# Expert stage written as a pipeline over its four groups, and the weighing of V moved between two exponential tiles

### What does this kernel compute?

```python
def _L1_ffn_ref(x, w_router, w_fc, w_proj):
    logits = jnp.einsum('bsd,ed->bse', jax.lax.stop_gradient(x), w_router)
    weights = jax.nn.softmax(logits, axis=-1)
    indices = jnp.argmax(weights, axis=-1)
    onehot = jax.nn.one_hot(indices, NUM_EXPERTS, dtype=x.dtype)
    h = jnp.einsum('bsd,ehd->bseh', x, w_fc)
    h = jnp.where(h >= 0, h, 0.5 * h)
    h = h * h
    out = jnp.einsum('bseh,edh,bse->bsd', h, w_proj, onehot)
    return out
...
x = x + 0.5 * _L0_ffn_ref(...)     # six attention and feed-forward layers, windows of 32
x = x + _L0_attn_ref(...)          # linear attention
x = x + 0.5 * _L0_ffn_ref(...)
x = x + 0.5 * _L1_ffn_ref(_layernorm(x, axis=-1), L1_ffn_w_router, L1_ffn_w_fc, L1_ffn_w_proj)
x = x + _L1_attn_ref(_layernorm(x, axis=-1), L1_attn_w_q, ...)
x = x + 0.5 * _L1_ffn_ref(_layernorm(x, axis=-1), L1_ffn_w_router, L1_ffn_w_fc, L1_ffn_w_proj)
```

### What does the change do?

The loop over the four groups is written out. The stages of a group become functions, and TensorE issues the routing of the next group and its widening between the choice, the spreading and the narrowing of the present one; VectorE and ScalarE get matching orders. The normalized group, its transpose, the squared hidden and the gated hidden get two buffers each. The square is now taken before the gate (the gate is 0 or 1), so that gating on VectorE is the last step ahead of narrowing. The copy of the turned one-hot choice goes from VectorE to ScalarE. In the attention stage, weighing V moves from behind the two tiles of scores by key to between them. Removed lines are those of the kernel above and are left out of the diff.

```diff
@@ -914,73 +914,137 @@
                 dve.tensor_tensor(xs, xs, bias[:, 0, :].unsqueeze(1).broadcast_to([P, TPB, D]), ALU.add)
...
+        ex_y = [stage8[:, 4 * i:4 * i + 4, :] for i in range(2)]
+        ex_yT = [yT8[:, 4 * i:4 * i + 4, :] for i in range(2)]
+        ex_l = flat(kT[:, :, :, :]).rearrange("p (m t) -> p m t", m=4)
+        ex_h2 = [flat(buf[:, :, :, :, :]).rearrange("p (m t) -> p m t", m=4) for buf in (turn1, sq)]
+        ex_g2 = [flat(turn2[:, :, :, :, :]).rearrange("p (m t) -> p m t", m=4),
+                 flat(qkr[:, :, :]).rearrange("p (m t) -> p m t", m=4)]
+        EG = TILES // 4
         def experts_pe(pe, c):
...
+            def route(j):
+                n = EG * c + j + 1
                 pe.wait_ge(sem("ex_normed"), 4 * n)
                 for i in range(4):
...
+                    mm = pe.transpose(bank[0][:, P * i:P * i + P], ex_y[n % 2][:, i, :], ident[:, :])
                 mm.then_inc(sem("ex_turned"), 1)
                 pe.wait_ge(sem("ex_yT"), n)
                 for i in range(4):
...
+                    mm = pe.matmul(bank[1][:, NE * i:NE * i + NE], ex_yT[n % 2][:, i, :], wrT[:, :], start=True,
+                                   stop=True)
                 mm.then_inc(sem("ex_logits"), 1)
...
+            def widen(j, m):
+                n = EG * c + j + 1
+                k = 4 * (n - 1) + m
+                if k >= 2:
+                    pe.wait_ge(sem("ex_leaky"), k - 1)
+                pe.matmul(bank[3 + m % 2][:, :], wT[:, 8 + m, :], ex_yT[n % 2].rearrange("p a b -> p (a b)"),
+                          start=True, stop=True).then_inc(sem("ex_fc"), 1)
+            def choose(j):
+                n = EG * c + j + 1
                 pe.wait_ge(sem("ex_onehot"), n)
                 for i in range(4):
                     mm = pe.transpose(bank[2][0:NE, P * i:P * i + P], onehot[:, i, :], ident[:, :])
                 mm.then_inc(sem("ex_onehot_turned"), 1)
                 pe.wait_ge(sem("ex_onehotT"), n)
+            def spread(j, m):
+                n = EG * c + j + 1
+                k = 4 * (n - 1) + m
+                if k >= 2:
+                    pe.wait_ge(sem("ex_gated"), k - 1)
+                pe.matmul(bank[5 + m % 2][:, :], selb[:, m, :], onehotT[:, :, :].rearrange("p a b -> p (a b)"),
+                          start=True, stop=True).then_inc(sem("ex_gate"), 1)
+            def narrow(j):
+                n = EG * c + j + 1
+                if n > 1:
+                    pe.wait_ge(sem("ex_added"), n - 1)
                 for m in range(4):
...
+                    pe.wait_ge(sem("ex_gated"), 4 * (n - 1) + m + 1)
                     for i in range(4):
...
+                        mm = pe.matmul(bank[7][:, P * i:P * i + P], ex_g2[n % 2][:, m, P * i:P * i + P],
                                        wT[:, 12 + m, :], start=(m == 0 and i == 0), stop=(m == 3),
                                        skip_group_check=True)
                 mm.then_inc(sem("ex_out"), 1)
+            route(0)
+            for m in range(4):
+                widen(0, m)
+            for j in range(EG):
+                more = j + 1 < EG
+                if more:
+                    route(j + 1)
+                choose(j)
+                for m in (0, 2):
+                    spread(j, m)
+                    spread(j, m + 1)
+                    if more:
+                        widen(j + 1, m)
+                        widen(j + 1, m + 1)
+                narrow(j)
         def experts_act(act, c):
...
+            def keep(j):
+                n = EG * c + j + 1
                 act.wait_ge(sem("ex_turned"), n)
...
+                act.activation(ex_yT[n % 2], bank[0][:, :].rearrange("p (a b) -> p a b", a=4), ACT.Copy).then_inc(
                     sem("ex_yT"), 1)
+            def halve(j, m):
+                n = EG * c + j + 1
+                k = 4 * (n - 1) + m
+                act.wait_ge(sem("ex_fc"), k + 1)
+                if k >= 4:
+                    act.wait_ge(sem("ex_squared"), k - 3)
+                act.activation(ex_l[:, m, :], bank[3 + m % 2][:, :], ACT.Copy, scale=0.5).then_inc(
+                    sem("ex_halved"), 1)
+            def square(j):
+                n = EG * c + j + 1
                 for m in range(4):
...
+                    if m % 2 == 0:
+                        halve(j, m)
+                        halve(j, m + 1)
+                    act.wait_ge(sem("ex_leaky"), 4 * (n - 1) + m + 1)
+                    if n > 2:
+                        act.wait_ge(sem("ex_gated"), 4 * (n - 3) + m + 1)
+                    act.activation(ex_h2[n % 2][:, m, :], ex_l[:, m, :], ACT.Square).then_inc(sem("ex_squared"), 1)
+            keep(0)
+            square(0)
+            for j in range(EG):
+                n = EG * c + j + 1
+                if j + 1 < EG:
+                    keep(j + 1)
+                act.wait_ge(sem("ex_onehot_turned"), n)
+                if n > 1:
+                    act.wait_ge(sem("ex_gate"), 4 * (n - 1))
+                act.activation(onehotT[:, :, :], bank[2][0:NE, :].rearrange("p (a b) -> p a b", a=4),
+                               ACT.Copy).then_inc(sem("ex_onehotT"), 1)
+                if j + 1 < EG:
+                    square(j + 1)
         def experts_dve(dve, c):
...
+            def norm(j):
+                n = EG * c + j + 1
+                if n > 2:
+                    dve.wait_ge(sem("ex_turned"), n - 2)
                 for i in range(4):
...
+                    t = 4 * j + i
+                    dve.tensor_scalar(ex_y[n % 2][:, i, :], X[:, slot(t), :], mva[:, t, 0:1], rstda[:, t:t + 1],
+                                      ALU.subtract, ALU.mult).then_inc(sem("ex_normed"), 1)
+            def rank(j):
+                n = EG * c + j + 1
                 logits = bank[1][:, 0:4 * NE].rearrange("p (a e) -> p a e", e=NE)
                 dve.wait_ge(sem("ex_logits"), n)
+                if n > 1:
+                    dve.wait_ge(sem("ex_onehot"), n - 1)
+                    dve.wait_ge(sem("ex_onehot_turned"), n - 1)
                 dve.tensor_reduce(lmax[:, :], logits, AX.X, ALU.max).then_inc(sem("ex_lmax"), 1)
                 dve.wait_ge(sem("ex_lmax"), n)
                 dve.tensor_tensor(cand[:, :, :], logits, bc(lmax[:, :], NE), ALU.is_ge).then_inc(
@@ -994,22 +1058,46 @@
                 dve.wait_ge(sem("ex_first"), n)
                 dve.tensor_tensor(onehot[:, :, :], cand[:, :, :], bc(lmax[:, :], NE), ALU.is_equal).then_inc(
                     sem("ex_onehot"), 1)
...
+            def leak(j, m):
+                n = EG * c + j + 1
+                k = 4 * (n - 1) + m
+                dve.wait_ge(sem("ex_halved"), k + 1)
+                dve.tensor_tensor(ex_l[:, m, :], bank[3 + m % 2][:, :], ex_l[:, m, :], ALU.max).then_inc(
+                    sem("ex_leaky"), 1)
+            def gate(j, m):
+                n = EG * c + j + 1
+                k = 4 * (n - 1) + m
+                dve.wait_ge(sem("ex_squared"), k + 1)
+                dve.wait_ge(sem("ex_gate"), k + 1)
+                if n > 2:
+                    dve.wait_ge(sem("ex_out"), n - 2)
+                dve.tensor_tensor(ex_g2[n % 2][:, m, :], bank[5 + m % 2][:, :], ex_h2[n % 2][:, m, :],
+                                  ALU.mult).then_inc(sem("ex_gated"), 1)
+            norm(0)
+            norm(1)
+            rank(0)
+            for m in range(4):
+                leak(0, m)
+            for j in range(EG):
+                n = EG * c + j + 1
+                more = j + 1 < EG
+                if more:
+                    rank(j + 1)
+                for m in (0, 2):
+                    gate(j, m)
+                    gate(j, m + 1)
+                    if more:
+                        leak(j + 1, m)
+                        leak(j + 1, m + 1)
+                if j + 2 < EG:
+                    norm(j + 2)
                 dve.wait_ge(sem("ex_out"), n)
...
+                xs = X[:, slot(4 * j):slot(4 * j) + 4, :]
                 dve.scalar_tensor_tensor(xs, bank[7][:, :].rearrange("p (a b) -> p a b", a=4), 0.5, xs,
...
+                                         ALU.mult, ALU.add).then_inc(sem("ex_added"), 1)
@@ -1174,10 +1262,13 @@
                     turn_max(max_section(j))
                 if out_section(j) is not None:
                     turn_out(out_section(j))
...
+                tiles = exp_tiles(j)
+                for v in tiles[0:1]:
                     scores_by_key(v)
                 if weighed(j) is not None:
                     weigh(weighed(j))
+                for v in tiles[1:2]:
+                    scores_by_key(v)
             pe.wait_ge(sem("at_o"), SECTIONS)
             for i in range(4):
                 for j in range(4):
```

More of the change, by code:

```diff
@@ L914, in linear_dve @@
                 dve.tensor_tensor(xs, xs, bias[:, 0, :].unsqueeze(1).broadcast_to([P, TPB, D]), ALU.add)
[L917 to L921, removed]
+        ex_y = [stage8[:, 4 * i:4 * i + 4, :] for i in range(2)]
```

(45 more changed lines are left out.)

### What does the profiler show before the change?

The page is one execution under the profiler, slowest core; times in us unless marked ns, Lnnn a source line. Parts: engine busy times, 40 slices in busy tenths (PEclk is TensorE's granted clock), DMA queues, the critical chain, the costliest instruction groups (busy, mean ns, idle before and its releaser), DMA issues.

```text
span 4337.7 us, 161987 instructions
## 1 busy us (share of the span) xinstructions
PE 4006.5 (92%) x70897; PEld 2563.2 (59%) x70897; DVE 3070.5 (71%) x5228; ACT 2752.8 (63%) x4932; POOL 2741.4 (63%) x3746
## 2 busy tenths in 40 slices
PE   5999999999999999589999999999999976999985
PEld 3666666666666666356666666666666654333333
DVE  6777777777777776577777777777777744577744
ACT  3767677777767676167777767676777742366652
POOL 5877787777777776388777777777777750000000
PEclk8999999999999999799999999999999987599997
DMA  3000000000000000000000000000000000000000
GB/s 85 5 5 25 10 25 5 10 25 9 5 25 10 25 5 10 21 4 10 25 5 9 25 10 5 25 10 25 5 10 5 5 3 0 0 1 1 1 1 10
DMA packets 75304, 53.56 MB, mean 12 GB/s; under 512 B 48472, under 2 KB 71400, under 8 KB 72944
## 3 DMA queue, kind: packets, MB, share of 16 engines
q1 hardware_dynamic: 74608, 43.28, 3.6%
HBM read 35.93 MB, written 1.05 MB: 9 GB/s over the span
## 4 chain that ended last, share of the span: by engine, by line
PE 75%; DVE 13%; ACT 4%; issue 4%; POOL 3%; DVEq 0%; SPq 0%; POOLq 0%; DMA 0%; ACTq 0%
PE psum L339 12%; PE psum L404 8%; PE psum L350 8%; PE psum L361 8%; PE psum L423 7%; PE psum L386 5%; DVE turn L635 4%; PE psum L415 4%; PE psum L1155 3%; PE psum L503 3%; PE psum L493 3%; PE psum L486 3%; PE psum L1124 2%; DVE den L672 2%; PE psum L1143 2%
## 5 line engine op out<-in xcount | busy, mean ns | idle before, releaser
L635 DVE TENSOR_TENSOR turn<-psum,ropes 128x512 f32<-128x512 f32 x1536 | 946.5, 674 | 82.0 <-POOL qkr L736 53.3
L743 POOL TENSOR_TENSOR turn<-turn 128x1024 f32<-128x1024 f32 x384 | 903.7, 2376 | 8.3 <-DVE turn L635 8.2
L522 ACT ACTIVATE sq<-psum 128x512 f32<-128x512 f32 x768 | 455.5, 593 | 543.9 <-PE psum L339 543.9
L339 PE MATMUL psum<-wqkv,xT 128*128 128x512 f32 x1536 | 769.3, 624 | 8.6 <-DVE turn L635 6.6
L736 POOL TENSOR_TENSOR qkr<-turn,rn 128x1024 f32<-128x1024 f32 x384 | 727.2, 1914 | 1.0
L770 POOL TENSOR_TENSOR scratch<-scratch,rden 128x1024 f32<-128x1024 f32 x192 | 365.3, 1903 | 467.3 <-DVE rden L675 467.3
L404 PEld LDWEIGHTS psum<-scratch,V 32*64 32x64 f32 x29952 | 546.6, 132 | 182.4 <-issue 181.3
L404 PE MATMUL psum<-scratch,V 32*64 32x64 f32 (+1 forms) x29952 | 591.9, 222 | 6.3 <-issue 4.4
L361 PEld LDWEIGHTS psum<-ident,qkr 128*128 128x128 f32 x3072 | 325.9, 141 | 336.2 <-ACT kT L531 155.8
L361 PE MATMUL psum<-ident,qkr 128*128 128x128 f32 x3072 | 462.8, 283 | 11.7 <-POOL qkr L736 11.5
L350 PE MATMUL psum<-wqkv,xT 128*64 128x512 f32 x1536 | 415.4, 619 | 52.4 <-DVE turn L635 52.2
(11 more groups left out here) (182 smaller groups left out, 6518.0 us busy)
## 6 DMA issues: line engine op xcount, KB each, us to landing
wqkv<-in_L_ffn_Wqkv_dram SPq DMA_DIRECT2D x12, 1536.0 KB, 6.9
wo<-in_L_ffn_Wo_dram SPq DMA_DIRECT2D x12, 512.0 KB, 7.4
zs<-Y SPq DMA_DIRECT2D x192, 31.8 KB
w<-in_L_ffn_W_dram SPq DMA_DIRECT2D x12, 341.0 KB
zs<-Y SPq DMA_DIRECT2D x168, 0.2 KB
w<-in_L_ffn_W_dram SPq DMA_DIRECT2D x12, 128.0 KB
rope<-in_shape_consts_dram SPq DMA_DIRECT2D x1, 1024.0 KB
X<-in_L_attn_x_dram SPq DMA_DIRECT2D x2, 512.0 KB
```

The source lines that it names most:

```text
L339: pe.matmul(bank[b][:, :], xT[:, n // TPB % 2, bass.ts(n % TPB, P)], wqkv[n // TILES % 2][:, INNER * w:INNER * w + INNER].rearrange("p (h ...
L522: act.activation(sq[:, q // 2, q % 2, :, :], bank[QK_BANK[q]][:, :].rearrange("p (h d) -> p h d", d=RH), ACT.Square).then_inc(sem("squared ...
L635: e = dve.tensor_tensor(dst, src, tab.unsqueeze(1).broadcast_to([P, HEADS, RH]), ALU.mult)
L743: pool.tensor_tensor(t1, t1, turn2[:, w, :, :, :].rearrange("p a h d -> p (a h d)"), ALU.add).then_inc(sem("added"), 1)
```

### What were the times without the change?

| what | value |
|---|---|
| median of 3 runs | 4348.66 us (4320.82 to 4349.43) |
| profiled execution | 4339.44 us, span 4337.7 us, mean granted clock 0.959 |
| TensorE busy over the span | 4006.5 us, 92% |
| VectorE, ScalarE, GpSimd busy | 3070.5 us, 2752.8 us, 2741.4 us |
| first expert stage, first normalization to the end of its last addition and statistics | 3565.70 to 3653.38 us |
| attention stage, from there | to about 4249.96 us |
| second expert stage, first normalization to the end of the last addition | 4250.44 to 4332.09 us |

### What was predicted before the run?

One chain through TensorE, ScalarE and VectorE was taken to bound each expert group; in attention TensorE and ScalarE take turns. 36 us plus 18 us, 54 us off 4348.66 us, gave about 4295 us, range 4262 to 4330 us.

### Faster or slower?

The kernel now needs 1.4% less time.

The changed kernel takes 4271.89 us (median of 4, 4269.51 to 4286.53). Beside the runs of the kernel before at that time (4339.97 us, median of 4) the ratio is 0.9855, 95% interval 0.9828 to 0.9883: faster by 1.5%. The kernel before differs by up to 58 us from one execution to the next. Three later sets of it have medians of 4327.02 us (17 executions), 4341.46 us (9) and 4326.89 us (8), with 4315.61 to 4373.24 us as the ends. Against the set beside it the gain is 68 us, against the later ones it is 55 to 70 us. The profile of the kernel before, at 4339.44 us, lies near the median of the set beside it.

The account below looks back on a forecast made before the run.

Parts of the forecast that it names:

- The experts: Both expert stages: running the next group's routing and widening inside the present group's hand-offs saves about 36 us in all.
- The split: Expert stages: three or four of four groups gain in each stage, 15 to 20 us a stage.
- one chain bounds a group: Expert stages: no engine is full; one chain through TensorE, ScalarE and VectorE bounds each group, 19.6 us between normalizations.
- two copies on ScalarE: Expert stages: about 1.5 us of waits per group was kept for these copies after the change.
- One step of the full pipeline: Expert stages: a steady group costs 14.5 us after the change, 5 us less than before.
- Narrowing: Expert stages: counted as 5.46 us of TensorE's own work in a group, within some 13 us.
- The order of the attention stage: Attention stage: weighing fills TensorE's waits for the next bank; at most 38 us can go, half counted, 18 us.
- The way to a slower kernel: Attention stage: ScalarE runs dry 0.5 us more in 128 odd slots; 64 us eat the experts' 36 us, about 4377 us.

### Why was the prediction right?

The forecast took 54 us off 4348.66 us: 36 us for the overlap of two groups in the expert stages and 18 us for the new place of the weighing. That gave 4295 us (4262 to 4330); the kernel takes 4271.9 us, inside the range and faster than before by 1.5%. The main cause of the gain is the overlap of two groups in the expert stages: with the changed kernel's own expert code, but the groups one after the other, it took 4309.9 us, 38.0 us more, and the attention stage was the same to 0.1 us.

- **The experts, 36 us forecast: right.** The two stages fell from 84.5 and 81.7 us to 62.7 and 68.6 us, 34.9 us in all; with the expert change alone they took 67.3 and 62.8 us, 36 us less than before, and taking out the overlap gave 38 us back. The split, 15 to 20 us a stage, was less exact: it was 21.8 and 13.1 us with both changes, 17.2 and 18.9 us with the expert change alone. The forecast that one chain bounds a group, and that TensorE would then wait only for two copies on ScalarE (1.5 us), is what the trace shows: 0.69 and 0.68 us.
- **One step of the full pipeline, from narrowing to narrowing, 14.5 us forecast: 13.5 us in the first stage, 16.4 and 14.0 us in the second.** Two errors met here, and that the stages still gave the forecast sum is in part luck. Narrowing was put in as 5.46 us of work, but that row stood at a mean granted clock of 0.69, just behind TensorE's waits; with the waits filled it took 3.73 us at 1.00. And the clock did not stay up in every stage: the step of 16.4 us ran at a mean of 0.71, the 13.5 us step at 0.87. It is not tied to the second stage, for with the expert change alone the first one was the longer, 67.3 us at 0.75 against 62.8 us at 0.82. The Trainium skill, page "TensorE: Matmul & The Clock Gate", section "Part 1: The HAM clock gate", gives the two levels, 1.2 and 2.4 GHz, and says that activity releases the lower one. The granted clocks of 0.50 and 1.00 in this trace agree with the levels, and the narrowing row with the direction.
- **The order of the attention stage, 18 us forecast: the mechanism was right, and the size as far as the order goes.** The mechanism was that weighing fills the time in which TensorE waits for ScalarE to empty the next bank. The matmuls of the score tiles waited 38.3 us for that before, 22.7 us after, and 19.7 us with the order changed alone. At full clock 16 weighings take 57.9 us and not 59.5 us, 1.6 us in each later lot of the stage; seven such lots make 11 us, to which I estimate 7 us in the first lot, as the next point tells. Weighing ahead of both tiles took 59.7 us, so the place counts, and not that V is weighed earlier; there, however, TensorE's bank waits stayed at 24.9 us and ScalarE waited longer for scores, so what is lost in that place is not the same wait. Alone, the order took 19.9 us off the median (4307.1 us against 4327.0 us), but its five executions lie in two groups over 30 us apart.
- **What the sum left out: the clock in the attention stage.** In the two profiles the stage fell by 33.3 us, of which 22 us lie in its first 16 weighings: there TensorE stood at half clock for 116 us before and for 65 us after. With the order changed alone and 106 us at half clock, the first 16 took 6.7 us less than before, so I estimate some 7 of the 22 us as the order's and 15 us as the shorter stretch's. No term of the forecast had those 15 us. It is not settled what ends the stretch. With the weighing between the tiles it had 65, 65 and 106 us in three kernels, with the weighing ahead of both 72 us; in the old order it had 116 us in three profiles, but 58 us where TensorE's gaps were filled with repeated matmuls, and that kernel's median (4329.9 us) was no better than before (4327.0 us).
- **How near the total comes to 54 us depends on the set it is counted from.** The medians of four sets of the kernel before run from 4327 to 4341 us, its single executions from 4316 to 4373 us. So the gain is 55 to 70 us, and 68 us against the executions taken beside the changed kernel; of the 14 us beyond the forecast, the shorter stretch explains about all by the estimate above. That 55 us against two of the sets is so near 54 us is luck. The forecast time itself was counted from 4348.66 us, which is above all four medians.
- **The way to a slower kernel did not come.** It had ScalarE run dry for 0.5 us more in each odd slot, because the second tile stands behind the weighing. At full clock ScalarE's wait for scores rose only from 16.9 to 17.7 us in 16 odd slots, 0.05 us each, while the stretch got 1.6 us shorter. In the whole stage the wait in one group of buffers fell from 110.4 to 100.3 us, but that follows the clock and not the order: with the order alone, in a profile with more time at half clock, it was 121.8 us, and in the old order with the gaps filled and a short stretch 100.7 us.

### What carries over to other kernels?

Where a stage walks through few groups and each engine waits for the next in turn, issue the next group's head inside the present group's hand-offs: here that gave 38 us of 170 in the expert stages, while the other edits to the group (the square ahead of the gate, one copy on another engine, the loop written out) gave nothing without the overlap. Where an engine stands at a bank that another engine has yet to empty, look for work in its queue that needs nothing newer than what is already there, and try it exactly at that wait: one place earlier or later lost all of the 1.6 us per 16 weighings again. Read a busy row of TensorE with the granted clock beside it before it goes into a sum as work.

### What did the runs show of the hardware?

TensorE can be recorded as busy and still stand at half clock for long: 107 of 116 us were busy in the stretch at 0.50 ahead of the rise in the kernel before. The matmuls there are mostly score tiles that use 32 rows, with weighings between them; the same mix then ran at 1.00 for over 400 us in the changed kernel. In that kernel's half-clock stretch weighing V took 1.90 us and not 1.05 us, and one step of the weighings 4.88 us and not 3.05 us. The rise fell at one of two places in eight profiles: behind the third to sixth weighing (the changed kernel, the groups in turn, the filled gaps, the weighing ahead of both tiles), or in the projections that use 128 rows, behind the 12th or 13th (the kernel before twice, the expert change alone, the order alone). The busy share does not part the two: short stretches of 65 and 58 us were busy for 58.9 and 51.0 us (91 and 88%), long ones of 116 and 105.6 us for 107.1 and 99.9 us (92 and 95%).

The section "HAM oscillation" of the page "TensorE: Matmul & The Clock Gate" of the Trainium skill puts the lower clock down to idle gaps of TensorE. The traces here agree only in part: in the kernel before the clock fell in every expert group, beside waits of up to 1.96 us, but in the changed kernel it still fell once in each step, with no wait above 0.69 us in the step of 13.5 us, and the long stretch with 92% busy time is not explained by it.

The time of one kernel differs between executions with the mean granted clock: the new order alone took 4302 to 4307 us three times, at 0.967 to 0.969, and 4338 to 4339 us twice, at 0.955 to 0.957. A comparison of two single profiles can therefore be wrong by 30 us here, and a single profile's stage times should be set against the medians before they are called the gain. Where two profiles have the same clock in the stage that did not change, they can be compared more closely: the groups in turn and the changed kernel, with 567.0 and 566.9 us in the attention stage, differ by 38.2 us in time and by 38.4 us in the expert stages.
